# A fused two-FFN and window-attention kernel: slots written out, units moved in front of the value matmuls

## The edit

- The hardware loop goes: all 21 slots are written out, on every engine, with constant semaphore values and addresses. The one-column "pause" instructions on DVE, ACT and POOL go with it.
- All units of a tile are issued in front of its value products; the scores of the next tile follow the products directly. Before, some units were "late", behind the products.
- ACT writes the masks right behind the copies of T, in front of the copies that empty the units' banks; these all stand in front of the U copies.
- The gates of a group go from tile 2 of one slot to tile 0 of the next one, behind k2 and v1; k2 now stands in front of v1. The banks of the list WORK are dealt anew.
- POOL does `difference(1)` before `square(0)`.

The core of the diff:

```diff
-WORK = [(0, "F"), (0, "out"), (0, "v1"), (0, "k2"),
+WORK = [(0, "F"), (0, "out"), (0, "k2"), (0, "v1"), (0, "G"),
         (1, "F"), (1, "out"), (1, "r2"), (1, "v2"),
-        (2, "F"), (2, "out"), (2, "zT"), (2, "G"), (2, "T1"),
+        (2, "F"), (2, "out"), (2, "zT"), (2, "T1"),
         (3, "F"), (3, "out"), (3, "T2"), (3, "k1"), (3, "r1")]
 WORK_BANK = {use: 6 + i % 2 for i, use in enumerate(WORK)}
...
-        def loop_slots(engine, slot):
-            for s in range(FIRST, LOOP_FROM):
-                slot(s, s)
-            with engine.Fori(0, LOOPS) as it:
-                for k in range(2):
-                    slot(it * 2 + (LOOP_FROM + k), LOOP_FROM + k)
-            for s in range(LOOP_FROM + 2 * LOOPS, LAST + 1):
+        def each_slot(slot):
+            for s in range(FIRST, LAST + 1):
                 slot(s, s)
...
@@ TensorE
-                def units(q, late):
-                    if q == 0 and not late and group(s + 2):
+                def units(q):
+                    if q == 0 and group(s - 2):
+                        ffn_k(0, "k2", 1, g - 2)
+                    if q == 0 and group(s + 2):
                         ffn_v(0, "v1", 0, g + 2)
-                    if q == 0 and late and group(s - 2):
-                        ffn_k(0, "k2", 1, g - 2)
-                    if q == 1 and not late and group(s - 2):
+                    if q == 0 and group(s + 1):
+                        gates(0)
+                    if q == 1 and group(s - 2):
                         ffn_r(1, "r2", 1, g - 2)
-                    if q == 1 and late and group(s - 2):
                         ffn_v(1, "v2", 1, g - 2)
-                    if q == 2 and not late and group(s + 2):
+                    if q == 2 and group(s + 2):
                         turn(2, "zT", z, s_zTp, g + 3, s_z, s_zT)
-                    if q == 2 and late and group(s + 2):
-                        gates(2)
-                    if q == 2 and late and group(s + 3):
+                    if q == 2 and group(s + 3):
                         turn(2, "T1", y[0], s_yTp[0], g + 4, s_y[0], s_yT[0])
-                    if q == 3 and not late and group(s - 1):
+                    if q == 3 and group(s - 1):
                         turn(3, "T2", y[1], s_yTp[1], g, s_y[1], s_yT[1])
-                    if q == 3 and not late and group(s + 3):
+                    if q == 3 and group(s + 3):
                         ffn_k(3, "k1", 0, g + 3)
-                    if q == 3 and late and group(s + 3):
                         ffn_r(3, "r1", 0, g + 3)
...
                     folded_queries(q)
-                    units(q, False)
+                    units(q)
                     if group(s):
                         products(q)
-                    units(q, True)
...
@@ ScalarE, behind the copies of T
-                    if q == 2 and group(s + 2):
-                        act.wait_ge(s_zTp, g + 3)
-                        act.activation(zT[cur][:, WINDOW:], work(2, "zT"), ACT.Copy).then_inc(s_zT, 1)
-                    if q == 1 and group(s - 2):
-                        tanh(1, "r2", 1, g - 2, s == 2)
-                    if q == 3 and group(s - 1):
-                        turned(3, "T2", 1, g - 1)
-                    if q == 3 and group(s + 3):
-                        relu(3, "k1", 0, g + 3)
                     if scored(s, q) and scored(s, q + 1):
...
                         op.then_inc(s_mask, 1)
+                    if q == 0 and group(s - 2):
+                        relu(0, "k2", 1, g - 2)
+                    if q == 1 and group(s - 2):
+                        tanh(1, "r2", 1, g - 2, s == 2)
+                    if q == 2 and group(s + 2):
+                        act.wait_ge(s_zTp, g + 3)
+                        act.activation(zT[cur][:, WINDOW:], work(2, "zT"), ACT.Copy).then_inc(s_zT, 1)
+                    if q == 2 and group(s + 3):
+                        turned(2, "T1", 0, g + 3)
+                    if q == 3 and group(s - 1):
+                        turned(3, "T2", 1, g - 1)
+                    if q == 3 and group(s + 3):
+                        relu(3, "k1", 0, g + 3)
+                        tanh(3, "r1", 0, g + 3, s == -3)
                     if group(s):
                         act.wait_ge(s_u, quad + 1)
...
-                    if q == 0 and group(s - 2):
-                        relu(0, "k2", 1, g - 2)
-                    if q == 2 and group(s + 3):
-                        turned(2, "T1", 0, g + 3)
+                    if q == 0 and group(s + 1):
+                        act.wait_ge(s_g, g + 2)
+                        act.activation(gate[nxt][:, :, :], gate[nxt][:, :, :], ACT.Exp, scale=-1.0).then_inc(s_gexp, 1)
...
-                    if q == 3 and group(s + 3):
-                        tanh(3, "r1", 0, g + 3, s == -3)
...
@@ VectorE
-                    dve.memset(pause[:, 2:3], 0.0)
...
                     if q == 0 and group(s + 2):
                         gated(0, "v1", 0, g + 2)
+                    if q == 0 and group(s + 1):
+                        dve.wait_ge(s_gp, g + 2)
+                        dve.tensor_tensor(gate[nxt][:, :, :],
...
```

More of the change, by code:

```diff
@@ L12 @@
 FIRST, LAST = -3, GROUPS + 1
-LOOP_FROM, LOOPS = 2, 5
 HQ = HEADS * WINDOW
@@ L113, in macaron @@
         ra, rt, nscale, nbias = (sb(n, [128, 3 * TILES]) for n in ("ra", "rt", "nscale", "nbias"))
-        pause = sb("pause", [128, 4])
-        act_pause = sb("act_pause", [128, 3])
-        pool_pause = sb("pool_pause", [128, 1])
         y = [sb(f"y{i}", [128, TILES, DIM]) for i in range(2)]
@@ L213, in slot @@
                     sp.dma_start(z_prev[cur][0:32, 1:TILES, :, :], z_parts[96:128, 0:TILES - 1, :, :]).then_inc(s_zk, 16)
-            loop_slots(sp, slot)
+            each_slot(slot)
             sp.wait_ge(s_store, 16 * GROUPS)
@@ L279, in slot @@
                 cur, nxt = s % 2, (s + 1) % 2
[L281 to L284, removed]
                 def turn(q, kind, src, done, value, made, freed):
@@ L317, in gates @@
                 def gates(q):
-                    pe.wait_ge(s_zT, g + 3)
+                    pe.wait_ge(s_zT, g + 2)
                     take(WORK_BANK[q, "G"])
                     for i in range(TILES):
-                        tokens = zT[cur][:, WINDOW + 128 * i:WINDOW + 128 * i + 128]
+                        tokens = zT[nxt][:, WINDOW + 128 * i:WINDOW + 128 * i + 128]
                         op = mm(work(q, "G")[:, 16 * i:16 * i + 16], tokens, wg[:, :], start=True, stop=True)
                     op.then_inc(s_gp, 1)
-                    holder[WORK_BANK[q, "G"]] = (s_g, g + 3)
-                def units(q, late):
-                    if q == 0 and not late and group(s + 2):
+                    holder[WORK_BANK[q, "G"]] = (s_g, g + 2)
+                def units(q):
+                    if q == 0 and group(s - 2):
+                        ffn_k(0, "k2", 1, g - 2)
+                    if q == 0 and group(s + 2):
                         ffn_v(0, "v1", 0, g + 2)
-                    if q == 0 and late and group(s - 2):
-                        ffn_k(0, "k2", 1, g - 2)
-                    if q == 1 and not late and group(s - 2):
+                    if q == 0 and group(s + 1):
+                        gates(0)
+                    if q == 1 and group(s - 2):
                         ffn_r(1, "r2", 1, g - 2)
-                    if q == 1 and late and group(s - 2):
                         ffn_v(1, "v2", 1, g - 2)
-                    if q == 2 and not late and group(s + 2):
+                    if q == 2 and group(s + 2):
                         turn(2, "zT", z, s_zTp, g + 3, s_z, s_zT)
-                    if q == 2 and late and group(s + 2):
-                        gates(2)
-                    if q == 2 and late and group(s + 3):
+                    if q == 2 and group(s + 3):
                         turn(2, "T1", y[0], s_yTp[0], g + 4, s_y[0], s_yT[0])
-                    if q == 3 and not late and group(s - 1):
+                    if q == 3 and group(s - 1):
                         turn(3, "T2", y[1], s_yTp[1], g, s_y[1], s_yT[1])
-                    if q == 3 and not late and group(s + 3):
+                    if q == 3 and group(s + 3):
                         ffn_k(3, "k1", 0, g + 3)
-                    if q == 3 and late and group(s + 3):
                         ffn_r(3, "r1", 0, g + 3)
@@ L435, in slot @@
                         fold_weights()
-            loop_slots(pe, slot)
+            each_slot(slot)
         @block.scalar
@@ L476, in normalise @@
                     act.wait_ge(s_stat, g + 1 - FIRST)
-                    act.activation(act_pause[:, which:which + 1], cst[:, 0:1], ACT.Copy)
                     for i in range(TILES):
@@ L547, in slot @@
                         act.activation(z_parts[:, :, 0, :], z[:, :, :], ACT.Copy).then_inc(s_zhi, 1)
-                        act.wait_ge(s_g, g + 3)
```

(27 more changed lines are left out.)

## What the kernel has to compute

```python
def ffn(x):                       # x_prev: x shifted by one token
    r = sigmoid((mu_r * x + (1 - mu_r) * x_prev) @ W_r.T)
    k = relu((mu_k * x + (1 - mu_k) * x_prev) @ W_k.T) ** 2
    return r * (k @ W_v.T)
def attn(x):                      # q, k, v from rms_norm(x) @ W_qkv
    out = softmax(mask(q @ k.T / 8)) @ v          # per head and window
    out = out * sigmoid(rms_norm(x) @ W_gates + b_gates)   # one gate per head
    return out @ W_out
x = x + 0.5 * ffn(layernorm(x))
x = x + attn(layernorm(x))
x = x + 0.5 * ffn(layernorm(x))
```

## Baseline

| what | value |
|---|---|
| time, median of 3 (lowest to highest) | 915.63 us (915.38 to 917.02) |
| profiled execution: time, span | 914.63 us, 912.8 us |
| granted TensorE clock, mean share of full speed | 0.978 |
| PE busy | 832.1 us, 91% of the span |
| DVE busy | 728.4 us, 80% |
| ACT busy | 617.7 us, 68% |
| POOL busy | 116.5 us, 13% |
| chain that ended last, by engine | PE 54%, DVE 25%, ACT 9%, issue 9% |

### One profiled run, no edit

The page is one execution under the profiler, slowest core; times in us unless marked ns, Lnnn a source line. Parts: engine busy times, 40 slices in busy tenths (PEclk is TensorE's granted clock), DMA queues, the critical chain, the costliest instruction groups (busy, mean ns, idle before and its releaser), DMA issues.

```text
span 912.8 us, 18971 instructions
## 1 busy us (share of the span) xinstructions
PE 832.1 (91%) x6557; PEld 592.7 (65%) x6557; DVE 728.4 (80%) x2116; ACT 617.7 (68%) x1231; POOL 116.5 (13%) x132
## 2 busy tenths in 40 slices
PE   2577999999999999999999999999999999999864
PEld 2554666677666776677667776666677667766553
DVE  3336888898888888798888888878888888887962
ACT  2464767868687776868686677858777676767542
POOL 0010000111211111111211111111201111101012
PEclk9788999999999999999999999999999999999997
DMA  8100000000000000000000000000000000000000
GB/s 262 39 23 22 1 24 2 23 1 14 24 13 23 11 23 9 26 0 12 22 12 23 12 23 0 24 14 13 23 13 24 13 23 1 13 23 13 1 13 23
DMA packets 18729, 20.08 MB, mean 22 GB/s; under 512 B 1888, under 2 KB 13024, under 8 KB 18528
## 3 DMA queue, kind: packets, MB, share of 16 engines
q1 hardware_dynamic: 17936, 19.17, 6.7%
q10 hardware_dynamic: 720, 0.02, 0.0%
HBM read 6.86 MB, written 4.19 MB: 12 GB/s over the span
## 4 chain that ended last, share of the span: by engine, by line
PE 54%; DVE 25%; ACT 9%; issue 9%; DMA 1%; DVEq 0%; POOL 0%; SPq 0%; ACTq 0%; POOLq 0%
PE ps L418 13%; PE ps L367 10%; PE ps L394 5%; DVE P L727 4%; DVE m_half L664 4%; PE ps L305 4%; ACT t L518 3%; PE ps L298 3%; PE ps L377 3%; PE ps L379 3%; PE ps L378 3%; ACT P_hi L510 3%; DVE d_half L683 2%; PE ps L400 2%; PE ps L322 2%
## 5 line engine op out<-in xcount | busy, mean ns | idle before, releaser
L418 PE MATMUL ps<-fold_vo,U 128*128 128x128 f32 x2048 | 242.2, 277 | 11.6 <-DVE tanh_r L710 9.4
L418 PEld LDWEIGHTS ps<-fold_vo,U 128*128 128x128 f32 x2048 | 238.6, 193 | 18.7 <-issue 13.0
L510 ACT ACTIVATE P_hi<-P 128x1024 f16<-128x1024 f32 x64 | 67.7, 1058 | 184.6 <-DVE P L727 184.6
L518 ACT ACTIVATE t<-ps 128x512 f32<-128x512 f32 x256 | 142.5, 604 | 8.0 <-PE ps L379 1.4
L538 ACT ACTIVATE U<-ps 128x512 f32<-128x512 f32 x256 | 131.7, 603 | 16.6 <-PE ps L400 15.7
L664 DVE TRANSPOSE_TENSOR_REDUCE m_half<-ps 128x16 f32<-128x512 f32 x128 | 89.3, 709 | 54.5 <-PE ps L367 48.4
L367 PE MATMUL ps<-t,zT 128*32 128x512 f32 x1024 | 124.8, 606 | 4.0 <-issue 2.6
L738 DVE TENSOR_TENSOR P_lo<-P,P_hi 128x1024 f16<-128x1024 f32 x64 | 78.1, 1220 | 39.6 <-ACT P_hi L510 39.6
L377 PE MATMUL ps<-zT_hi,fold_qk_lo 128*128 128x512 f32 x256 | 101.2, 395 | 0.0
L379 PE MATMUL ps<-zT_hi,fold_qk_hi 128*128 128x512 f32 x256 | 100.6, 393 | 0.0
L378 PE MATMUL ps<-zT_lo,fold_qk_hi 128*128 128x512 f32 x256 | 100.1, 391 | 0.0
(11 more groups left out here) (96 smaller groups left out, 1228.3 us busy)
## 6 DMA issues: line engine op xcount, KB each, us to landing
z_own<-z_parts SPq DMA_DIRECT2D x16, 256.0 KB, 2.4
out_dram<-x SPq DMA_DIRECT2D x16, 256.0 KB, 2.3
z_prev<-z_parts SPq DMA_DIRECT2D x16, 192.0 KB, 2.5
t<-in_L_attn_W_qkv_dram SPq DMA_DIRECT2D x1, 1536.0 KB, 9.0
z_prev<-z_parts SPq DMA_DIRECT2D x16, 48.0 KB, 2.1
x<-in_L_attn_x_dram SPq DMA_DIRECT2D x2, 256.0 KB, 6.3
t<-in_L_attn_W_out_dram SPq DMA_DIRECT2D x1, 512.0 KB, 10.7
cst<-in_constants_dram SPq DMA_DIRECT2D x1, 344.0 KB, 5.6
```

The costliest lines, as they stand in the source:

```text
L418: op = mm(work(q, "out")[:, 0:128], U[:, h, :, :].rearrange("p b q -> p (b q)"), fold_vo[:, h, :], start=(h == 0), stop=(h == HEADS - 1))
L510: act.activation(P_hi[:, :, :], P[q % 2][:, :, :], ACT.Copy).then_inc(s_phi, 1)
L518: act.activation(t[(s + ahead) % 2][:, h, :], prod(j), ACT.Copy).then_inc(s_tev, 1)
```

## Expected

TensorE was taken to bound the repeating part, about 51.6 us for four tiles, except one DVE- then ACT-paced stretch. Eleven full slots cost about 15 us, part slots 1 or 2, loop gap gives 2.6 back: about +13, 929 us, range 911 to 938.

## On the chip

About level: a run takes 0.35% more time than it did.

| | before | changed |
|---|---|---|
| time, median of 20 runs (lowest to highest) | 916.42 us (912.39 to 923.22) | 920.17 us (918.45 to 922.36) |
| ratio to before, 95% interval | | 1.0035 [1.0018, 1.0051] |
| span of the profiled execution | 912.8 us | 918.1 us |
| from slot to slot, full slots | 51.55 us | 52.42 us |

The changed kernel is 0.35% slower.

The account below looks back on a forecast made before the run.

Parts of the forecast that it names:

- the stretch of a slot that DVE and then ACT pace: From tile 1's maxima to tile 2's T copies; claimed not shortened, apart from pause instructions of about 0.06 us.
- the term of 1 or 2 us lost in the part slots: Slots other than the eleven full ones; claimed to cost 1 or 2 us, beside about 15 us for the full ones.
- the two waits: TensorE waits 1.1 us in tile 3 (r1, for T2's bank) and about 0.7 in tile 0 (gates, for k2 relu).
- Units in front of the values: Three or four units moved ahead of the value matmuls, 0.89 us each instead of 1.09: about 0.7 us a slot gained.
- U's wait in tile 2: ACT's masks, zT, T1 and U copies (2.07) before the next projection: about 0.65 us lost against TensorE's shorter list.
- TensorE's part of the slot: Per full slot: gains 0.7 and 0.4, less 1.1, 0.7 and 0.65, leaves 1.35 to 1.5 us lost.
- T1: Transpose falling into TensorE's existing wait before tile 2's values (0.38 us); counted as a gain of 0.4 us a slot.
- The loop: Written-out slots run at the looped slots' pace; only one gap of 2.6 us in the loop can go.

## Review

### Why the forecast's direction held and its size did not

The forecast was 929 us, 13 us slower; measured were 3.75 us (916.42 to 920.17). Direction and main cause were right. Two steps of the sum failed. The first is that the change would not shorten the stretch of a slot that DVE and then ACT pace, apart from 0.06 us: it shortened it by 0.5 us, so the eleven full slots lost 9.5 us and not about 15. The second is the term of 1 or 2 us lost in the part slots, the slots at the start and the end in which only some of the groups' work runs: in the two profiled executions what lies outside the eleven slots gained 1.6 us, 6.7 at the start less 1.1 in the last full slot and 4.0 at the end.

- **The main cause is that ACT writes the masks in front of the copies that free the banks of r1 and the gates, which now stand in front of the value products.** With the copies of k2, T2 and k1 put back in front of the masks, and all else as changed, the kernel takes 898.2 us, 2% less than before the change, and a slot 50.69 us instead of 52.42: these waits make the change a loss, and the rest of it is a gain. The forecast read 1.1 and 0.7 us for the two waits from the rows of before; taken away one at a time they measure 1.04 and 0.68 us a slot. In the old order of units the same place of the masks costs nothing (51.29 us a slot for 51.28), so it takes both halves of the change. The Trainium skill, "Perfetto Trace Analysis", section "Matmuls", says that independent matmul groups should rotate through PSUM banks, so that the emptying of one overlaps the next group's matmuls. The traces agree: two banks do for these units until the emptying is put off by two masks (1.11 us).

- **Units in front of the values were to save 0.20 us each, 0.7 us a slot; with the two that were tested it came to nothing.** The forecast took the 0.20 us from rows of two different units, v1 in front of the values (0.89) and r1 behind them (1.09). But r1 holds TensorE as long in front: 1.09 us from its start to that of the next row in the changed kernel (485.47 to 486.56). In the kernel before (PE timeline, window 450 to 505), behind the values, it is 1.08:

```profile
487.61 1.16 PE L305 MATMUL ps<-ffn_wT,xr 128*128 128x128 f32 x8
488.69 1.92 PE L367 MATMUL ps<-t,zT 128*32 128x512 f32 x16
```

  Why r1 differs from v1 in this is not shown. v2 and k2 did save about 0.2 us each as rows, v2 in the stretch that DVE paces. Against that, the scores now follow the values directly, the U copies have less time, and the next projection is through about 0.17 us later relative to F. In the kernel with the three copies in front, so without the bank waits, v2 and r1 put back behind the values gave 50.61 us a slot for 50.69, no more. The forecast counted the saving and not that return.

- **U's wait in tile 2 was over-sized.** It was put at 0.65 us. The projection started 0.60 us after F where 0.34 is usual in the kernel before, so about 0.26. The forecast gives no working; the durations of ACT's rows, masks, zT, T1 and U copies, add up to about 4.4 us, but from the end of the T copies (472.22) to that of the U copies (476.18) ACT took 3.96, since its rows overlap by about 0.1 us each.

- **The stretch that DVE paces did get shorter; the forecast said that it would not.** From F of tile 1 to the values of tile 2 it went from 21.48 us (451.45 to 472.93) to 20.98 (451.39 to 472.37). The F rows, in the kernel before and in the changed one:

```profile
451.45 0.50 PE L412 MATMUL ps<-factor_rows,blocks_r 128*128 128x512 f32 x1
...
451.39 0.51 PE L396 MATMUL ps<-factor_rows,blocks_r 128*128 128x512 f32 x1
```

  About half of it comes from the pauses, the one-column instructions, which the forecast priced at their own 0.06 us. With slots written out and all pauses taken out, nothing else changed, the stretch is 21.23 us; the slot gained 0.29 us, 0.24 of it from POOL's pause alone. POOL's square (it squares the k activations) held a DVE instruction with two inputs in SBUF: that took 0.59 us with the pause and 0.43 without it. The other half comes from the gates in tile 0, by which that instruction comes when the square is over, and takes 0.17 us: with the gates alone put back in tile 2 it takes 0.50 again and the stretch 21.29 us.

- **That TensorE's part of the slot came out as forecast is in part luck.** It lost about 1.4 us (from the values of tile 2 to F of the next tile 1, 31.4 us for 30.0), where the forecast had 1.35 to 1.5. The two waits were right; but the gain of 0.7 us from units in front was too large, and that was offset by U's wait, too large as well, and by T1, which was counted as a gain of 0.4 us and took 0.56 off TensorE there (475.25 to 475.81 in the trace of before). Less the 0.5 that DVE's stretch gained, that is the measured 0.87.

- **The gain at the start was left out.** The forecast put part slots at 1 or 2 us more; until slot 0 the changed kernel was 6.7 us quicker. In the start-up slots nothing hides the gates: TensorE issued them in front of the first scores, and they waited for a copy that ACT made last. Put back in their own slot, they cost 6.6 us until slot 0 (174.15 us for 167.56), and 3.9 us in the kernel with the three copies in front (172.72 for 168.87); single executions differ by some us here, but all eight kernels with the gates in their own slot took longer (172.7 to 178.0) than all six with them moved (167.6 to 170.7). They were priced in a full slot only, where they are nearly neutral once nobody waits for a bank (50.82 us in tile 2, 50.69 in tile 0).

- **The loop was read rightly.** Written-out slots kept the pace (51.57 us for 51.55), and one gap of 2.6 us went; the written-out kernel measured 0.9960 [0.9939, 0.9982] of before. The Trainium skill, "Runtime: NRT & Kernel Launch", section "Instruction fetch mechanics", says that a taken branch to a target outside the small window of fetched instructions stalls the engine. The trace of before has a gap on the chain at one of the loop's turns only; at the others the pace does not change. That the gap was such a stall, no run shows.

- **The end cost more than forecast**, 4.0 us in the profiled executions. 1.5 of it is tile 0 of slot 14, with the gates and their wait (13.99 us from F to F for 12.50). Another 1.5 is the projection before the last, 5.25 us for 3.73. PE, window 874 to 892 of the changed kernel, by stretch (us, then busy time and count of PE, PEld, DVE, ACT and POOL, granted clock, DMA share, GB/s):

```profile
878.00:882.00 4.00, 0.89 (x13) 0.35 (x10) 3.47 (x11) 3.07 (x7) 0.00 (x0) 1.00 0.00 0
882.00:886.00 4.00, 4.00 (x22) 3.90 (x22) 2.42 (x2) 1.56 (x3) 0.00 (x0) 0.58 0.01 4
```

The granted clock was 0.58 in the projection's stretch, so mostly its lower level of 1.2 GHz, after four microseconds with TensorE mostly idle; in the kernel before it was 1.00 there. Such a slow projection before the last (4.90 us and more) stands in three of the six profiled kernels with the old order of units, and in seven of the eight with the new one, so it does not need the change; whether the change makes it likelier stays open, as does the rest of the end.

The sum as it should have been, in spans: start -6.7, eleven slots at 0.87 us +9.5, loop gap -2.6, last full slot +1.1, end +4.0: +5.3 us.

### What to carry to other kernels

When two engines hand banks to one another, look at order on both sides at once: work put earlier on the one is worth nothing if the other empties the bank behind something that nobody needs yet; here three copies moved in front of the masks turned 0.35% slower into 2.0% faster. A row's saving counts only if both rows are of the same unit, and after asking what the time that it removes was covering. Price each piece in the start-up and in the end apart from the steady part: work that is free in a full slot stood on the chain there.

### What the runs showed of the hardware

A tiny instruction on POOL cost time on DVE. `m_parts`, a DVE instruction of the scores' maxima, 128x16 with two inputs in SBUF, takes 0.17 us alone; where POOL's square ran beside it in tile 1, it ended 0.03 us after that instruction, 0.43, 0.50 or 0.59 us long in the traces shown, depending on when the square began. The Trainium skill, "SBUF — State Buffer", section "SBUF: two separate sides", says that VectorE instructions with two SBUF inputs and GpSimd instructions that read SBUF take a shared port pair as an exclusive lock, so that the later one blocks entirely. The traces agree, and so does the run that only took POOL's pauses out, two a slot of 0.19 us each: 0.24 us less in every slot.
